# An expert stage written out over 80 chunks instead of looped over pairs of experts

### What is the reference?

```python
cap = int(np.ceil(T * TOP_K / E * CAP_FACTOR))        # 1280 rows for each of 16 experts
...
buf = buf.at[exp_idx, pos_c].add(ln2[tok] * keep[:, None].astype(dtype))
h1 = jax.nn.gelu(jnp.einsum('ech,efh->ecf', buf, moe_w1))     # 256 -> 512
h2 = jnp.einsum('ecf,ehf->ech', h1, moe_w2)                   # 512 -> 256
out_ent = h2[exp_idx, pos_c] * (gate * keep.astype(dtype))[:, None]
moe_out = jnp.zeros((T, H_), dtype).at[tok].add(out_ent)
```

### Which lines change?

The loop over pairs goes on every engine. Its body becomes a Python loop over all 80 chunks (16 experts on GpSimd), so that the code is written out. The wait on a register's value becomes a wait on a constant, the initial increments of the semaphores go and the first chunks leave those waits out, the addresses of loads and stores become constants, and `turn_rows(i + 1)` and `rows_out(i + 1)` run ahead for every chunk except the last. Buffers, tiles and the arithmetic stay. The diff, cut to its core:

```diff
-            UNROLL = 2 * CHUNKS
...
-                    with sp.Fori(0, NX // 2) as b:
-                        for i, odd, c, p in steps(b):
-                            hold(sp, rows_turned, b * UNROLL + i + 1, sp_passed)
...
+                    for i in range(N_CHUNKS):
+                        if i >= 2:
+                            sp.wait_ge(rows_turned, i - 1)
+                        sp.dma_start(rows_in[i % 2][:], chunk_of(buf_d, i)).then_inc(rows_loaded[i % 2], 16)
...
-                    with act.Fori(0, NX // 2) as b:
...
+                    for i in range(N_CHUNKS):
+                        p = i % 2
+                        for half in range(2):
+                            act.wait_ge(e_up, 2 * i + half + 1)
+                            if half == 0 and i >= 2:
+                                act.wait_ge(e_down, i - 1)
+                            for dst in (hid[p], hid_s[p][0]):
+                                act.activation(dst[:, 2 * half:2 * half + 2].rearrange("p f c -> p (f c)"),
+                                               bank[half][:], ACT.Gelu_apprx_tanh).then_inc(e_hid, 1)
+                        if i:
+                            store(i - 1)
+                    store(N_CHUNKS - 1)
...
-                    with pe.Fori(0, NX // 2) as b:
...
-                        turn_rows(0)
-                        for i, odd, c, p in steps(b):
-                            if i + 1 < UNROLL:
-                                turn_rows(i + 1)
...
-                            if i:
-                                down(i - 1)
-                        down(UNROLL - 1)
...
+                    turn_rows(0)
+                    for i in range(N_CHUNKS):
+                        x, p = i // CHUNKS, i % 2
+                        if i + 1 < N_CHUNKS:
+                            turn_rows(i + 1)
+                        if i % CHUNKS == 0:
+                            pe.wait_ge(weights_split, 4 * x + 2)
+                        pe.wait_ge(rows_split, 2 * i + 2)
...
+                        if i:
+                            down(i - 1)
+                    down(N_CHUNKS - 1)
...
-                    with pool.Fori(0, NX // 2) as b:
-                        for odd in range(2):
...
+                    for x in range(NX):
+                        odd = x % 2
...
-                    with dve.Fori(0, NX // 2) as b:
...
-                        rows_out(0)
-                        for i, odd, c, p in steps(b):
-                            if i + 1 < UNROLL:
-                                rows_out(i + 1)
...
-                        result_out(UNROLL - 1)
...
+                    rows_out(0)
+                    for i in range(N_CHUNKS):
+                        p = i % 2
+                        if i + 1 < N_CHUNKS:
+                            rows_out(i + 1)
...
+                    result_out(N_CHUNKS - 1)
```

More of the change, by code:

```diff
@@ L1640, in build, with chunk_of @@
             rows_split, hid_split, weights_split = sem("e_rows_split"), sem("e_hid_split"), sem("weights_split")
[L1641 to L1646, removed]
+            N_CHUNKS = NX * CHUNKS
+            def chunk_of(dram, i):
+                return dram.rearrange("(t i p) e -> p t i e", p=P, i=2)[:, i]
             with nc.Block() as block:
@@ L1650, in _ @@
                 def _(sp):
-                    with sp.Fori(0, NX // 2) as b:
-                        for i, odd, c, p in steps(b):
-                            hold(sp, rows_turned, b * UNROLL + i + 1, sp_passed)
-                            sp.dma_start(rows_in[p][:], buf_d.rearrange("(t i p) e -> p t i e", p=P, i=2)
-                                         [:, bass.ds(b * UNROLL + i, 1)].rearrange("p a i e -> p (a i) e")).then_inc(rows_loaded[p], 16)
+                    for i in range(N_CHUNKS):
+                        if i >= 2:
+                            sp.wait_ge(rows_turned, i - 1)
+                        sp.dma_start(rows_in[i % 2][:], chunk_of(buf_d, i)).then_inc(rows_loaded[i % 2], 16)
@@ L1658, in _ @@
                 @block.scalar
                 def _(act):
-                    act.sem_inc(e_hid, HID_AHEAD)
-                    for q in h2_out:
-                        act.sem_inc(q, 16)
-                    with act.Fori(0, NX // 2) as b:
[L1665 to L1669, removed]
-                        for i, odd, c, p in steps(b):
[L1672 to L1678, removed]
-                            if i:
-                                store(i - 1)
-                        store(UNROLL - 1)
@@ L1682, in _, with store @@
-                    for q in h2_out:
-                        act.wait_ge(q, 16 * NX * CHUNKS // 2 + 16)
+                    def store(i):
+                        act.wait_ge(h2_made, i + 1)
+                        act.dma_start(chunk_of(h2_d[0:SLOTS], i), h2[i % 2][:]).then_inc(h2_out[i % 2], 16)
+                    for i in range(N_CHUNKS):
[9 more added lines that the diff above has]
+                            store(i - 1)
@@ L1685, in _ @@
+                    store(N_CHUNKS - 1)
+                    for q in h2_out:
+                        act.wait_ge(q, 16 * N_CHUNKS // 2)
                 @block.tensor
                 def _(pe):
-                    pe.sem_inc(rows_turned, AHEAD)
-                    pe.sem_inc(e_up, 2 * AHEAD)
-                    pe.sem_inc(e_down, EXPERTS_AHEAD)
-                    with pe.Fori(0, NX // 2) as b:
[L1692 to L1707, removed]
-                            for r in range(2):
[L1709 to L1712, removed]
-                        turn_rows(0)
-                        for i, odd, c, p in steps(b):
-                            if i + 1 < UNROLL:
-                                turn_rows(i + 1)
[L1718 to L1729, removed]
-                                down(i - 1)
-                        down(UNROLL - 1)
@@ new lines, in turn_rows @@
+                    def turn_rows(i):
+                        p = i % 2
+                        pe.wait_ge(rows_loaded[p], i // 2 * 16 + 16)
+                        if i >= 2:
+                            pe.wait_ge(rows_made, 2 * i - 2)
+                        for j in range(HALVES):
+                            for r in range(2):
+                                mm = pe.transpose(bank[2 + p][:, j * CHUNK + r * P:j * CHUNK + r * P + P],
+                                                  rows_in[p][:, r, j * P:(j + 1) * P], ident[:])
+                        mm.then_inc(rows_turned, 1)
@@ new lines, in down @@
+                    def down(i):
+                        x, p = i // CHUNKS, i % 2
+                        if i >= 2:
+                            pe.wait_ge(h2_made, i - 1)
+                        pe.wait_ge(weights_split, 4 * x + 4)
+                        pe.wait_ge(hid_split, 2 * i + 2)
+                        for r in range(2):
+                            mm = split_product(pe, bank[4 + p][:, r * E:(r + 1) * E],
+                                               [[w[:, f, r * P:(r + 1) * P] for w in hid_s[p]] for f in range(FC)],
+                                               [[w[:, f] for w in down_s[x % 2]] for f in range(FC)])
+                        mm.then_inc(e_down, 1)
@@ new lines, in _ @@
+                    turn_rows(0)
+                    for i in range(N_CHUNKS):
+                        x, p = i // CHUNKS, i % 2
+                        if i + 1 < N_CHUNKS:
[3 more added lines that the diff above has]
+                        pe.wait_ge(rows_split, 2 * i + 2)
+                        for f in range(FC):
+                            if f % 2 == 0 and i >= 1:
+                                pe.wait_ge(e_hid, 4 * i - 2 + f)
+                            mm = split_product(pe, bank[f // 2][:, f % 2 * CHUNK:f % 2 * CHUNK + CHUNK],
+                                               [[w[:, j, f * P:(f + 1) * P] for w in up_s[x % 2]] for j in range(HALVES)],
+                                               [[w[:, j] for w in rows_s[p]] for j in range(HALVES)])
+                            if f % 2:
+                                mm.then_inc(e_up, 1)
+                        if i:
+                            down(i - 1)
@@ L1733, in _ @@
+                    down(N_CHUNKS - 1)
                 @block.gpsimd
                 def _(pool):
-                    with pool.Fori(0, NX // 2) as b:
-                        for odd in range(2):
[L1738 to L1748, removed]
+                    for x in range(NX):
+                        odd = x % 2
+                        pool.dma_start(up_w[odd][:], a["w1_t"][x].rearrange("(j p) f -> p j f", p=P)).then_inc(weights_in[odd], 16)
+                        pool.dma_start(down_w[odd][:], a["w2_t"][x].rearrange("(j p) f -> p j f", p=P)).then_inc(weights_in[odd], 16)
+                        if x >= 2:
+                            pool.wait_ge(e_down, (x - 1) * CHUNKS)
+                        pool.wait_ge(weights_in[odd], x // 2 * 32 + 32)
```

(65 more changed lines are left out.)

### What does the profiler show before the change?

The page is one execution under the profiler, slowest core; times in us unless marked ns, Lnnn a source line. Parts: engine busy times, 40 slices in busy tenths (PEclk is TensorE's granted clock), DMA queues, the critical chain, the costliest instruction groups (busy, mean ns, idle before and its releaser), DMA issues. The chain is left out here.

```text
span 2363.7 us, 46002 instructions
## 1 busy us (share of the span) xinstructions
PE 1926.7 (82%) x12647; PEld 1689.6 (71%) x12648; DVE 1495.1 (63%) x3800; ACT 838.4 (35%) x1983; POOL 921.7 (39%) x1404
## 2 busy tenths in 40 slices
PE   2777777648899688996999999999678898678888
PEld 1555555437599675996999999999555888564887
DVE  2688778745456454564776776776565678565677
ACT  1454444316333253331333333333343233343332
POOL 4344444315545255452321222121362354461453
PEclk9888887769999899998999999999788999788999
DMA  4324223111311113111433333332342022341122
GB/s 142 112 98 147 98 98 115 36 49 50 108 32 57 45 50 104 31 49 63 125 92 108 109 113 102 103 115 73 99 121 83 28 66 70 95 122 54 35 66 68
DMA packets 154783, 196.89 MB, mean 83 GB/s; under 512 B 19913, under 2 KB 140047, under 8 KB 152542
## 3 DMA queue, kind: packets, MB, share of 16 engines
q1 hardware_dynamic: 111598, 124.26, 16.8%
q0 software_dynamic: 16928, 49.43, 6.7%
q10 hardware_dynamic: 26064, 20.99, 2.7%
HBM read 107.34 MB, written 88.21 MB: 83 GB/s over the span
## 5 line engine op out<-in xcount | busy, mean ns | idle before, releaser
L126 PE MATMUL bank<-rows_hi,up_hi 128*128 128x256 f32 x640 | 194.9, 304 | 41.6 <-DVE rows_lo L1769 34.3
L1677 ACT ACTIVATE hid<-bank 128x512 f32<-128x512 f32 x160 | 95.8, 599 | 265.6 <-PE bank L128 222.4
L127 PE MATMUL bank<-rows_lo,up_hi 128*128 128x256 f32 x640 | 188.0, 294 | 0.0
L128 PE MATMUL bank<-rows_hi,up_lo 128*128 128x256 f32 x640 | 187.9, 294 | 0.0
L128 PE MATMUL bank<-down_hi,hid_lo 128*128 128x256 f32 x640 | 181.2, 283 | 0.0
L126 PE MATMUL bank<-down_hi,hid_hi 128*128 128x256 f32 x640 | 181.1, 283 | 0.0
L127 PE MATMUL bank<-down_lo,hid_hi 128*128 128x256 f32 x640 | 181.1, 283 | 0.0
L1786 DVE TENSOR_TENSOR hid_lo<-hid,hid_hi 128x512 fp32r<-128x512 f32 x160 | 126.9, 800 | 71.5 <-ACT hid_hi L1677 69.5
L1085 POOL DMA_INDIRECT job_picked<-h_d,where x128 | 135.0, 1055 | 92.2 <-issue 28.5
L1082 POOL DMA_INDIRECT buf_d<-lt,where x128 | 131.3, 1025 | 93.2 <-issue 69.9
L126 PEld LDWEIGHTS bank<-rows_hi,up_hi 128*128 128x128 f32 x640 | 130.0, 203 | 44.6 <-issue 42.8
(11 more groups left out here) (301 smaller groups left out, 5870.0 us busy)
## 6 DMA issues: line engine op xcount, KB each, us to landing
buf_d<-zeros SPq DMA_DIRECT2D x16, 1280.0 KB, 7.4
rows_in<-buf_d SPq DMA_DIRECT2D x80, 256.0 KB, 3.0
h_d<-h ACTq DMA_DIRECT2D x80, 256.0 KB, 3.2
xa<-in_x SPq DMA_DIRECT2D x20, 512.0 KB, 4.8
x<-in_x SPq DMA_DIRECT2D x16, 512.0 KB, 4.9
after_d<-after SPq DMA_DIRECT2D x16, 512.0 KB, 3.0
ln_d<-ln SPq DMA_DIRECT2D x16, 512.0 KB, 3.3
lt<-ln_d SPq DMA_DIRECT2D x64, 128.0 KB
```

The lines of the kernel that those rows point to most:

```text
L126: pe.matmul(dst, hi, mhi, start=start and i == 0, stop=False)
L127: pe.matmul(dst, hi, mlo, start=False, stop=False)
L128: mm = pe.matmul(dst, lo, mhi, start=False, stop=end)
L1677: act.activation(dst[:, 2 * half:2 * half + 2].rearrange("p f c -> p (f c)"), bank[half][:], ACT.Gelu_apprx_tanh).then_inc(e_hid, 1)
```

### How fast was the old version?

| What | Number |
|---|---|
| median time of 3 runs | 2357.47 us |
| profiled execution: its own time, its span | 2365.32 us, 2363.7 us |
| TensorE matmul busy in the span | 1926.7 us (82%) |
| VectorE, ScalarE, GpSimd busy in the span | 63%, 35%, 39% |
| first row load issued in the expert stage | 1112.8 us |
| last start of a down-projection's matmul | 1673.0 us |
| matmuls recorded in 1112 to 1680 us | 4160 |
| mean granted clock in 1112 to 1680 us | 0.95 |
| instruction queues q8, q14 over the span | 1.25 MB, 0.96 MB |

### What was expected?

The prediction took TensorE to set the expert stage's pace, losing time at seven borders between pairs: 34.3 us of waits plus about 12.6 us of clock, 47 us gained, giving 2311 us, range 2303 to 2330 us.

### Faster or slower?

The edit saved 2.2% of the run time.

The kernel now takes 2304.41 us (median of 4 runs, 2300.42 to 2310.01) against 2358.14 us for the kernel before (4 runs): 53.7 us less, a ratio of 0.9775 with a 95% interval of 0.9751 to 0.9800. The forecast was 2311 us, in a range of 2303 to 2330.

A forecast was written before the change was run, and what follows sets the result against it.

The forecast's parts named there:

- What bounds the stage: Expert stage: TensorE sets the pace away from pair ends, matmuls every 0.12 us without idle time, other engines waiting for it.
- The wait of 4.90 us at seven borders, 34.3 us: Between pairs of experts, TensorE's next up-projection waits 4.90 us for VectorE's chain; seven such waits, 34.3 us in all.
- Turning the first rows ahead takes the stop off the path: At pair borders, turning and splitting the next pair's first rows early removes VectorE's chain and the slow restart, 47 us together.
- The clock, estimated at 7 x 1.8 = 12.6 us: After each border's restart, TensorE's granted clock is 0.50 and matmuls are 0.21 us apart; about 1.8 us each, 12.6 us.
- The sum of 47 us: Over the seven borders, 34.3 us of waits plus about 12.6 us of clock, all on the path.
- The load had been said to bring little: ScalarE's eight table loads become one and bring little of their own; no size given.
- Stalls of the straight code, the way to a slower kernel: Instruction stalls of 0.8 us in each of 80 chunks would cost 64 us, giving 2374 us; chance of slower 0.06.

### Why the time came out near the forecast though one step was wrong

The change took away TensorE's stop at each of the seven borders between pairs of experts. TensorE's stretch from the first up-projection to the last down-projection fell from 549.0 to 496.3 us, by 52.7 us, and the kernel from 2358.14 to 2304.41 us. The cause is that work now crosses the border: the next pair's first rows are turned ahead of it, and the last down-projection comes behind it. A loop with the same order of work across it measured 496.4 us in that stretch and 2303.47 us in all (2360.95 us for the kernel before, timed beside it), while written-out code with the old stop at each border measured 541.6 us and 2350.31 us (2355.26 us beside it).

- **What bounds the stage: right.** TensorE was said to set the pace away from the borders, with matmuls every 0.12 us. After the change it waits for nothing in the stretch and is busy in all of its 496.3 us.
- **The wait of 4.90 us at seven borders, 34.3 us: right in size, and all of it gone.**
- **Turning the first rows ahead takes the stop off the path: this step failed.** The prediction gave the whole gain to the first chunk's rows. With that alone, in the loop, the stretch fell only to 517.4 us, by 31.6 of the 52.7 us, and the kernel took 2323.34 us. A wait of 2.08 us stayed, one chunk later: the loop had drained its down-projections at the pair's end, so VectorE copied the last result before it could scale the second chunk's rows, and TensorE had only one up-projection of 2.9 us to cover a chain of 0.99 + 2.25 + 1.43 = 4.7 us. Most of the rest comes from the last down-projection, its copy and its store running behind the next pair's first up-projection: with these alone put back to the pair's end, the written-out code lost 17.4 us of the stretch. Carrying them in the loop gained 21.0 us (517.4 to 496.4), but there seven of ScalarE's eight table loads went as well. The change carries them too, and the prediction did not name it. That the time still came within 7 us of the forecast of 2311 us is in part luck: a gain that wasn't counted made up for what turning the rows alone doesn't bring.
- **The clock, estimated at 7 x 1.8 = 12.6 us: right, in kind and nearly in size.** With the pause filled by 38 unused matmuls the granted clock stayed at 1.00, and a pair's first up-projection took 2.85 us instead of 4.32 to 5.07; over seven borders that is 13.2 us. The filled kernel as a whole gained 10.8 us: the stage's start, filled as well, adds to that, and waits for GELU of 5.3 us instead of 0.8 take from it. The Trainium skill, "TensorE: Matmul & The Clock Gate", section "Loop structure matters more than you think", says that the loop nest decides whether matmuls stay at the full clock; this trace agrees, with a mean granted clock of 0.96 before and 1.00 after.
- **The sum of 47 us was short by 5.7 in the stretch.** Measured are 34.3 of waits on VectorE, 13.2 of clock, and 52.7 - 34.3 - 13.2 = 5.2 us that it left out. Of these, 0.8 us can be seen: the loop's repeated table load of 1.28 us held up GELU, and at two borders TensorE waited for it ahead of the second chunk, 0.42 us at the one at 1257 us. The load had been said to bring little, and in the trace before that holds, though not at the full clock: with the pause filled, the waits for GELU came to 5.3 us. How the rest divides was not measured.
- **Stalls of the straight code, the way to a slower kernel: didn't come.** The two instruction queues moved 1.72 and 1.04 MB instead of 1.25 and 0.96, and TensorE still wasn't idle in the stretch; loop and straight code with the same order are 0.1 us apart there.

Why the wait at the border was as long as 4.9 us shows in the kernel before:

```profile
1258.61 2.33 POOL L1748 TENSOR_TENSOR up_lo<-up_w,up_hi 128x1024 fp32r<-128x1024 f32 x1 [0.18 <-POOL up_hi L1747]
1258.91 2.32 DVE L1767 CAST rows_hi<-rows_t 128x512 fp32r<-128x512 f32 x1
```

VectorE's cast of the rows, 0.43 us at the median, took 2.32 us while GpSimd's subtraction of the new weights ran. In the kernel after it still takes 2.21 us there (GpSimd from 1185.38 to 1187.78 us, the cast from 1185.85 to 1188.06). The Trainium skill, "SBUF — State Buffer", section "Who interferes with whom", says that a cast in a two-port mode and a GpSimd instruction exclude one another, and the later one waits out the earlier. The trace agrees in order and time: the cast starts 0.47 us behind GpSimd's instruction and ends 0.28 us after it; which mode the cast is in, no run here shows. The change leaves this meeting in place and puts TensorE's products over it.

### What carries over to other kernels?

A pipelined loop body that fills at its head and drains at its end pays for both at every turn: list each thing that runs a step ahead or a step behind inside the body, and carry all of them over the loop's border, from one turn into the next. Carrying the step ahead alone gave 31.6 of 52.7 us here, because the wait moved to the next chunk. The code need not be written out for that; a loop with its first and last turn written out separately was as fast (496.4 us of product stretch against 496.3).

### What did the runs show of the hardware that was not expected?

- A pause of TensorE is not followed by a low clock at once, nor always. In the written-out code with the border kept, a pause of 4.48 us was followed by one step of 0.20 us and five of 0.11 to 0.13 us, and only from 0.8 us behind the restart were the matmuls 0.21 us apart. In the loop with rows turned ahead, two pauses of 2.08 us had different ends: around the one that ended at 1257.92 us the granted clock was 1.00, while after the one that ended at 1192.15 us it was 0.66 over five microseconds, with matmuls 0.21 us apart.
- Eight times as much straight code on the stage's engines cost TensorE nothing that can be seen: 506 matmuls start in each stretch of 60 us in the middle of the stage.
- Writing out is worth something as long as there is a stop (7.4 us of the stretch with the border kept, where ScalarE's table loads also fell from eight to one) and nothing once there is none (0.1 us).
